# State space stage reordered: all 16 states of one half of the tokens, then all 16 of the other, with other work set between the scans

**Trace summary.** One profiled execution on the slowest core, in us unless ns is written; L12 is line 12 of the kernel. 1 busy time (PEld: TensorE's weight loads), 2 busy tenths in 40 slices (PEclk: granted clock), 3 DMA queues, 4 the chain that ended last, 5 costly groups with the idle time before them and its releaser, 6 DMA issues. The chain is left out here.

```text
span 3864.3 us, 97882 instructions
## 1 busy us (share of the span) xinstructions
PE 3442.3 (89%) x39003; PEld 1703.8 (44%) x39003; DVE 2871.3 (74%) x3920; ACT 2329.9 (60%) x4575; POOL 1067.8 (28%) x1874
## 2 busy tenths in 40 slices
PE   5885999999999999984999582999999999999988
PEld 3442444444444444433666581444444444444435
DVE  5776788888888888854344896888888888888852
ACT  3663677777777777771332530777777777777663
POOL 4552223222222322201665002232222223222201
PEclk9997999999999999996999795999999999999998
DMA  3332222232222223201000002222322222232200
GB/s 98 75 79 58 61 55 60 55 77 61 56 63 54 59 58 75 57 12 25 1 0 1 0 0 61 53 60 56 76 63 54 63 54 59 62 70 63 49 16 22
DMA packets 165138, 194.88 MB, mean 50 GB/s; under 512 B 32166, under 2 KB 124123, under 8 KB 164715
## 3 DMA queue, kind: packets, MB, share of 16 engines
q1 hardware_dynamic: 164714, 189.03, 20.8%
HBM read 27.88 MB, written 2.10 MB: 8 GB/s over the span
## 5 line engine op out<-in xcount | busy, mean ns | idle before, releaser
L586 ACT ACTIVATE cross_Pr<-cross_sT 128x512 f32<-128x512 f32 (+1 forms) x3584 | 1833.6, 563 | 768.8 <-PE cross_sT L508 767.8
L649 DVE TENSOR_REDUCE cross_nm<-cross_ring 128x2 f32<-128x802 f32 x2048 | 1975.6, 991 | 323.7 <-PE cross_ring L474 295.3
L508 PE MATMUL cross_sT<-cross_Q,cross_K 64*128 64x256 bf16 x13312 | 1044.2, 273 | 49.3 <-ACT cross_Pr L586 42.2
L527 PE MATMUL cross_oT<-cross_Pr,cross_V 128*9 128x256 f32 x13312 | 1029.8, 381 | 0.0
L508 PEld LDWEIGHTS cross_sT<-cross_Q,cross_K 64*128 64x128 bf16 x13312 | 511.1, 95 | 771.8 <-ACT cross_Pr L586 637.1
L474 PE MATMUL cross_ring<-cross_K,cross_Q 64*128 64x401 bf16 x4096 | 662.3, 337 | 62.2 <-DMA cross_K<-cross_kparts 33.5
L401 POOL TENSOR_TENSOR cross_mp<-cross_nm,cross_one 128x8 bf16<-128x8 f32 x128 | 25.9, 202 | 1373.6 <-DVE cross_nm L654 1373.6
L527 PEld LDWEIGHTS cross_oT<-cross_Pr,cross_V 128*9 128x9 f32 x13312 | 197.6, 88 | 412.6 <-issue 245.1
L474 PEld LDWEIGHTS cross_ring<-cross_K,cross_Q 64*128 64x128 bf16 x4096 | 199.0, 94 | 202.7 <-DVE cross_nm L649 106.9
L1104 DVE TENSOR_TENSOR moe_rc<-moe_r,moe_bank 128x512 f32<-128x512 f32 x128 | 87.9, 687 | 170.8 <-ACT moe_r L995 170.8
L876 POOL TENSOR_TENSOR moe_hh<-moe_r,moe_rc 128x512 f32<-128x512 f32 x128 | 162.5, 1270 | 160.0 <-DVE moe_rc L1104 159.3
(11 more groups left out here) (296 smaller groups left out, 3035.7 us busy)
## 6 DMA issues: line engine op xcount, KB each, us to landing
cross_K<-cross_kparts SPq DMA_DIRECT2D x1152, 100.1 KB, 2.3
cross_in<-in_ctx_T_dram SPq DMA_DIRECT2D x32, 600.4 KB, 5.5
self_QK<-self_parts SPq DMA_DIRECT2D x144, 128.0 KB, 2.7
cross_Q<-cross_qparts SPq DMA_DIRECT2D x288, 64.0 KB, 2.1
X<-in_x_dram SPq DMA_DIRECT2D x4, 512.0 KB, 6.1
self_in<-in_x_T_dram SPq DMA_DIRECT2D x16, 128.0 KB, 2.3
cross_Q<-cross_mst SPq DMA_DIRECT2D x128, 16.0 KB, 1.8
out_dram<-X SPq DMA_DIRECT2D x1, 2048.0 KB, 8.7
```

The costliest lines, as they stand in the source:

```text
L508: mm = pe.matmul(sT[0:r, cfg.sT_bank(b, u + j), (c % 2) * S:(c % 2 + 1) * S], K[ROWS * j:ROWS * (j + 1), pair, t, s:s + r], Q[ROWS * j:ROW ...
L527: mm = pe.matmul(oT[32 * j:32 * j + VR, 0:S], V[0:r, b % VB, c, 4 * g + j, :], Pr[0:r, slot, (c % 2) * S:(c % 2 + 1) * S], start=(c == 0), ...
L586: act.activation(Pr[0:r, u % NPR, 0:nc_ * S], sT[0:r, cfg.sT_bank(b, u), 0:nc_ * S], ACT.Exp).then_inc(exped, 1)
L649: dve.tensor_reduce(nm4[:, g % 2, t, :, pk, blk], R.rearrange("p (j n) -> p j n", j=2)[:, :, 0:cfg.block], AX.X, ALU.max, negate=True).the ...
```

**Old kernel.**

| What | Value |
|---|---|
| Median of 3 runs (lowest to highest) | 3864.87 us (3863.64 to 3867.38) |
| The profiled execution | 3866.06 us |
| Its span, first to last instruction | 3864.3 us |
| Busy share of the span: PE, DVE, ACT, POOL | 89%, 74%, 60%, 28% |
| Mean granted TensorE clock | 0.958 |
| State space layer in the trace | 2108.55 to 2350.61 us |

**Task.**

```python
A = -jnp.exp(A_log)                                                     # 128 channels x 16 states
dt = jax.nn.softplus(jnp.einsum('bth,gh->btg', u, W_dt) + b_dt)
def step(state, inp):
    dt_t, u_t = inp
    dtA = dt_t[..., None]
    A_bar = jnp.exp(dtA * A)
    state = A_bar * state + dtA * B_mat * u_t[..., None]
    y_t = jnp.einsum('bhn,hn->bh', state, C_mat) + D_vec * u_t
```

**Change tried.** One half of the tokens is carried through the projection, the softplus and all 16 scans, and then the other. A scan is numbered k from 0 to 31 (half k // 16, state k % 16), and the two buffers of `decay` and `state` go by k % 2. What else changes:

- ACT, not DVE, copies the transposed banks into `u` (`take`). W_dt comes transposed from memory, so that its transpose falls away. The softplus has buffers of its own, two quarters deep (`small`, `one_e`, `ln`, `inv`).
- Before the first scan only the softplus of quarters 0 and 1 is done, with the two Ln together and the two inverse Exp together. The softplus of quarters 2 and 3 is set between scans 0 to 8 on DVE, and between the decays (`fade`) on ACT; its last products (`fix`, `dtu`) go to POOL.
- PE opens the banks of the second half with D times u after the products of scan 15.
- The statistics of the first half's four blocks (`moments`) stand on DVE behind scans 18, 21, 24 and 27; their square roots and their scaling into X are POOL's. The second half's blocks follow the last scan on DVE, with a buffer for every block, and the scaling of a block is set behind the statistics of the next.
- The loops over states are written out.

```diff
@@ gpsimd
-            with pool.Fori(0, NBLK) as i:
...
+            for q in (2, 3):
+                pool.wait_ge(err_ready, q + 1)
+                pool.wait_ge(inv_ready, q + 1)
+                pool.tensor_tensor(small[:, q % 2, :], small[:, q % 2, :], inv[:, q % 2, :], ALU.mult)\
+                    .then_inc(fix_ready, 1)
+            for q in (2, 3):
+                pool.wait_ge(dt_ready, q + 1)
+                pool.tensor_tensor(part(dtu, q), part(dt, q), part(u, q), ALU.mult).then_inc(dtu_ready, 1)
+            for i in range(NBLK):
+                pool.wait_ge(gathered, BT * (i + 1))
+                pool.tensor_tensor(blk(rstd, i), mv[:, i * BT:(i + 1) * BT, 1], eps[:, :], ALU.add).then_inc(rooted, 1)
...
+                if i < HB:
+                    pool.wait_ge(rooted, 2 * i + 2)
+                    for t in range(i * BT, (i + 1) * BT):
+                        pool.tensor_scalar(X[:, t, :], y[:, t, :], mv[:, t, 0:1], rstd[:, t:t + 1],
+                                           ALU.subtract, ALU.mult).then_inc(normed, 1)
@@ tensor
+            for h in range(2):
+                pe.wait_ge(z_ready, 2 * h + 2)
+                for k in range(h * HT, (h + 1) * HT):
+                    weigh(u[:, k * P:(k + 1) * P], k, diag[:, N, :], True)
+                for n in range(N):
+                    k = h * N + n
+                    pe.wait_ge(scanned, k + 1)
+                    for t in range(HT):
+                        mm = weigh(state[:, k % 2, t * P:(t + 1) * P], h * HT + t, diag[:, n, :], False)
+                        if n == N - 1 and t % BT == BT - 1 and t != HT - 1:
+                            mm.then_inc(summed, 1)
+                    mm.then_inc(summed if n == N - 1 else added, 1)
@@ scalar
+            def logs(q):
+                act.wait_ge(one_ready, q + 1)
+                act.activation(ln[:, q % 2, :], one_e[:, q % 2, :], ACT.Ln).then_inc(ln_ready, 1)
...
+            fade(0)
+            fade(1)
+            smallest(2)
+            fade(2)
+            smallest(3)
+            fade(3)
+            logs(2)
+            logs(3)
+            fade(4)
+            inverse(2)
+            fade(5)
+            inverse(3)
+            for k in range(6, 2 * N):
+                fade(k)
@@ vector
+            for k in range(2 * N):
+                scan(k)
+                if k in (0, 1):
+                    z(k + 2)
+                elif k in (2, 3):
+                    plus_one(k)
+                elif k in (4, 5):
+                    error(k - 2)
+                    soft(k - 2)
+                elif k in (7, 8):
+                    settle(k - 5)
+                elif N < k and (k - N) % 3 == 2 and (k - N) // 3 < HB:
+                    moments((k - N) // 3)
+            moments(HB)
+            for i in range(HB + 1, 2 * HB):
+                moments(i)
+                norm(i - 1)
+            norm(2 * HB - 1)
```

More of the change, by code:

```diff
@@ L1278, in _, with take @@
[L1278 to L1287 removed]
+            def take(b):
+                act.wait_ge(turned, b + 1)
+                act.activation(u[:, b * BLK:(b + 1) * BLK], bank[:, b, :], ACT.Copy).then_inc(u_ready, 1)
@@ new lines, in _ @@
+            for b in range(HB):
+                take(b)
+            act.wait_ge(small_in, 16 * 5)
+            act.activation(neg_a[:, :], neg_a[:, :], ACT.Exp).then_inc(rates, 1)
+            smallest(0)
+            smallest(1)
+            for b in range(HB, 2 * HB):
+                take(b)
+            logs(0)
+            logs(1)
+            inverse(0)
+            inverse(1)
+            fade(0)
[3 more added lines that the diff above has]
+            smallest(3)
@@ L1289, in _, with z @@
+            fade(3)
[7 more added lines that the diff above has]
+                fade(k)
         @block.vector
         def _(dve):
[L1291 to L1294 removed]
+            def z(q):
+                dve.wait_ge(proj, 2 * q + 2)
+                dve.tensor_scalar(part(dt, q).rearrange("p (a n) -> p a n", a=2), bank[:, 2 * q:2 * q + 2, :],
+                                  bias[:, 0:1], None, ALU.add).then_inc(z_ready, 1)
@@ L1347, in _ @@
-            per = 1 + 3 * BT
-            dve.wait_ge(added, 2 * N + 2)
-            for i in range(NBLK):
-                if i > 0:
-                    dve.wait_ge(ln_dve, i * per)
-                dve.tensor_tensor(y[:, :, :], bank[:, i, :].rearrange("p (t f) -> p t f", t=BT), tiles(X, i),
-                                  ALU.add).then_inc(ln_dve, 1)
-                layernorm(dve, y, X, i, stats, mv, rstd, ln_dve, i * per + 1, ln_pool, 2 * i + 2, seen)
+            for q in range(2):
+                plus_one(q)
@@ new lines, in _ @@
+            for q in range(2):
+                error(q)
+            for q in range(2):
+                soft(q)
+            for q in range(2):
+                fix(q)
+                settle(q)
+            for q in range(2):
+                dve.wait_ge(dt_ready, q + 1)
+                dve.tensor_tensor(part(dtu, q), part(dt, q), part(u, q), ALU.mult).then_inc(dtu_ready, 1)
+            for k in range(2 * N):
[11 more added lines that the diff above has]
+                    moments((k - N) // 3)
```

253 lines of the change are left out of this document (131 added, 122 removed).

**Outcome.** Change in run time: -0.63%.

The changed kernel took **3838.26 us** (median of 4 runs, 3836.31 to 3842.95) beside 3864.26 us for the kernel before: a ratio of 0.9937, with a 95% interval of 0.9920 to 0.9954. It is 26.0 us faster; forecast were 17.5. Its profiled execution took 3838.84 us, with a span of 3836.2 us.

A forecast was written before the change was run, and what follows sets the result against it. DVE's 139.2 us of scans were taken as the floor. First part -31.8, scans +24.4, tail -26.5 and POOL's holding +16.4 sum to -17.5 us: 3847.4 us against a median of 3864.87, range 3828 to 3855.

The forecast's parts named there:

- First part: Layer's start up to scan 0: preparing half the tokens, by pairs, starts scan 0 earlier, -31.8 us.
- Tail: Norm after the last scan: only four blocks left, pipelined, 14.3 us against 40.8, -26.5 us.
- Inserted work and the two forecast waits: Among the scans: DVE pays passes 11.3 and statistics 8.6 us, and waits 4.3 at scan 4, 2.9 at scan 18.
- the cold start: First products at scan 0: PE's slow clock, 2.66 us paid before, goes, covered by two biases and scan 1.
- Scans are held by POOL: Among the scans: POOL instructions reading SBUF hold DVE's scans, +16.4 us, of which 9.2 for two fix and two dtu.
- the rival that they are not held: Among the scans: POOL holds no scan, so the change gives -33.9 us, or 3831 us; chance 0.30.
- the price of the norm work on POOL: First half's norm: of 11.5 us POOL work, 2.9 to 11.5 reach scans or tail; the middle, 7.2, taken.
- after that gaps are short again: PE among the scans: clock falls only at scan 4 or 5, where DVE's work covers the slow products; no cost.
- As a rival it was priced for every scan: PE's clock at 0.50 throughout the scans: products take 6.9 us per scan, +83 us, 3890 us; chance 0.06.

The follow-up runs named there:

- fix_on_dve: The changed kernel with the last products of quarters 2 and 3 (fix, dtu) moved from POOL back to DVE; layer 213.3 us, ratio to before 0.9931.
- ahead_normtail: The changed kernel with all softplus ahead of scan 0 and all eight blocks' statistics and scalings in the tail on DVE; layer 201.7 us, ratio to before 0.9904.

**Why the prediction was right, and where it was not.**

**First part: right.** Scan 0 came 27.0 us into the layer (27.5 forecast).

**Tail: right** in this kernel (13.8, 14.3 forecast), but with less margin than I saw: POOL's last scaling ended at 2310.6, half a microsecond before the tail's first statistics were done. Every experiment that took a wait out of the scans and left the scalings on POOL made it late (tails of 14.2 to 18.7 us).

**Inserted work and the two forecast waits: right.** Passes over the second half 10.4 us (11.3), statistics 4 x 1.96 = 7.8 (8.6), scan 4 4.43 (4.3), scan 18 2.52 (2.9); the cold start was covered as said.

**Scans are held by POOL: right in kind, and the rival that they are not held fell.** The two fix and two `dtu` cost 7.2 us (9.2).

**The step that failed is the price of the norm work on POOL**, "I take the middle, 7.2". Its short instructions cost the scans about 0.1 us (scan 21 alone; the mean in fix_on_dve is that of before), far less than the lower end of 2.9. I had priced each by its length, as if POOL were let in at once and then held DVE. It is POOL that waits, and its scalings ran mostly in gaps that DVE left anyway, under the `moments` or in its waits.

**A second step failed the other way: "after that gaps are short again".** The clock fell in gaps of 2.43 us and one of 2.09, although a gap of 3.02 us had kept it before, and one of 2.61 us and the fourth of 2.43 us kept it here: the length of the gap alone does not decide. With the waits at scans 8 and 10 this cost 1.22 + 0.18 + 1.09 + 1.31 + 1.31 = 5.1 us, where the sum had nothing. As a rival it was priced for every scan (+83 us); it came at a few.

So the scans cost 34.7 us and not 40.8. In the table each instruction of DVE counts from its start to the start of the next, or to its own end where DVE then waits, so that overlaps are not counted twice:

| Term of the scans | Forecast | Measured |
|---|---|---|
| passes over the second half | 11.3 | 10.4 |
| statistics | 8.6 | 7.8 |
| scans made longer by POOL | 16.4 | 7.0 |
| waits before scans, less the 2.7 of before | 4.5 | 9.4 |
| sum (of unrounded terms) | 40.8 | 34.7 |

The two large misses, 9.4 us too much for POOL and 4.9 too little for waits, went opposite ways, and that much of the agreement is luck. The result shows it, too: 3838.26 us lies inside the range of 3828 to 3855, but in neither of the two cases that it was put together from (3840 to 3855 where scans are held, 3828 to 3834 where they are not).

**What the forecast didn't ask** is what the overlap is worth. ahead_normtail has the pairing and the pipelining of the change and no overlap of softplus or norm with the scans, and its layer is 15.6 us shorter. The change gained 24.7 us in spite of its overlap.

**What to carry to other kernels.**

Work moved beside a stage is free only if the engine that limits this stage doesn't do it: here DVE limits the scans, and 12.2 us taken off the front came back as 23.1 among them, 10.4 as DVE's own passes and the rest in the main as scans that POOL held and as waits. Before giving work to POOL beside DVE instructions with two SBUF inputs, count both directions: how long DVE is held (about 2 us for each product of 1024 columns) and how late POOL becomes (a scaling of 0.79 us waited up to 13.5), and what stands behind POOL. And when a wait is taken away, look at what used its gap.

**What the runs showed of the hardware.**

- POOL's fills go on beside scans undisturbed (0.95 us); its products with two tensors wait out one scan and hold the next (6.4 us, the scan 2 us); its instructions with one tensor wait longer (up to 13.5 us) and hold less (0.8 us with 1024 columns, 0.1 with 128).
- The granted clock fell to 0.50 after 2.43 us without a product three times of four, and filling the gap to 0.65 us kept it at 1.00.
- A scan behind another scan starts 4.32 us after it (138.19 / 32); one behind another instruction takes 4.42.
